# The place of the expert tile in a step of an attention and expert kernel

## The chip, the cores and the metric

The kernel runs on one core of a Trainium2 chip. The metric is the time of one execution on the device in microseconds; lower is better.

## What is computed

The reference takes x of 4 x 1024 tokens with 128 channels and normalises it (xn). Two branches read xn, and the result is x + attention(xn) + experts(xn).

```python
x = x + positions                                   # attention, 16 heads of 8
logits = einsum('bhqd,bhkd->bhqk', Q, K) / scale * scale_matrix
out = einsum('bhqk,bhkd->bhqd', softmax(logits), V) @ Wo.T + bo
...
mask = top-2 of softmax(xt @ gate_w + gate_b)       # experts, 8 of them
h1 = relu(einsum('th,ehf->etf', xt, w1) + b1)       # 128 -> 512
out = einsum('eth,te->th', einsum('etf,efh->eth', h1, w2) + b2, mask)
```

All is in float32. The attention branch ends with a residual and a layer norm of its own.

## The kernel before, in words

**Windows and steps.** Attention runs in NW = 32 windows, each for four heads of one batch and half of the queries (512). A window has 8 steps (t = 0 to 7), one for each tile of 128 keys. In a step PE computes four tiles of logits (u = 0 to 3, `logits`, L694, keys on partitions, 512 queries in the columns), ACT exponentiates each from its PSUM bank into `probs` (L1047), and PE multiplies the four of the step before with V (`product`, L705, with one column of ones for the sums, accumulated in bank 6 over the window). The exponent needs each query's maximum. It is computed two windows ahead: each step also has two items, of two matmuls each (`max_half`, L659, banks 0 to 3), and DVE reduces each item (L1306). In step 1 PE turns the maxima of the window after this one (`turn_max`, L675) into bank 2, ACT copies them out (`take_turned`, L1002), and the second item of that step, which needs banks 2 and 3, waits for the copy (`max_wait` with `turned=3`, L648). POOL splits them into parts and SP stores these into the rows of `QS` (L481).

**The expert tiles.** The router's work is done ahead: tokens are placed into 72 blocks of 128 slots, three a window, in windows 6 to 29 (`FFN_FIRST`, `FFN_WINDOWS` = 24). A block needs two expert tiles. `hidden` (L730) is eight matmul passes from the first weights, which ACT reads with four activations of 128 columns with bias and relu (`take_hidden`, L1028). `results` (L742) is eight passes from the second weights and a transpose of the next block's tokens (L711), which ACT reads with one copy (`take_results`, L1039). The steps with an expert tile are `FFN_STEPS` = 0, 1, 2, 4, 5, 6: hidden in steps 0, 2 and 5, results in 1, 4 and 6. Steps 3 and 7 have none. Window 5 has a single transpose in its step 7 (`first_turn`). POOL adds the bias to a block's results, scatters them and loads the weights of the block one window on (`place_results`, L1528 and L1531; `load_weights`, L1519).

**What sets the order.** Each engine runs its instructions in the order in which the program has them; between engines there are semaphores. `pair` (L759) writes PE's order of a window by hand. A step is: item 2t with logits 0 and 1 between its halves, in step 1 the turned maxima, the expert tile, item 2t + 1 with logits 2 and 3, the product of the step before. `exponentials` (L1041) writes ACT's: exponentials 0 and 1, the expert tile's, exponentials 2 and 3; in step 0 the window's sums after exponential 3 (L1008), in step 1 the turned maxima after exponential 1.

**The banks.** Logits tiles and expert tiles share three banks (`NARROW` = 4, 5, 7), taken in turn: tile n of a window has bank n modulo 3, and PE may write it when ACT has read tile n - 3, which it learns from the semaphore `tile_out`, counted up by each tile read. `logits_tile` (L282) and `ffn_tile` (L286) give n for both kinds, and the two orders above have to fit them:

```python
pe.wait_ge(tile_out, first_tile(w) + (n + 1 - back + CREDIT_EXP))    # back is 3
```

Each pair of a maximum's half and a logits tile uses different rows of the PE array, so its two matmuls run at the same time. The last two windows have no items and other banks (`WIDE`).

Of the kernel before, what the change touches and what calls it, by code (L numbers as in the profile page):

```python
# [27 lines left out]
NC = S // CH  # L28
U = 4
# [12 lines left out]
LEAD = 2  # L42
# [44 lines left out]
def build(nc, x, rby, wqT, bq, wkT, bk, wvT, bv, woT, bo, gamma, beta, gate_w, gate_b, w1, b1T, w2, b2T,  # L87
          ident_in, freq, pos, rank_in, out):
    with ExitStack() as whole:
# [159 lines left out]
        def head_at(n):  # L249

            return (UH + n) % U
# [4 lines left out]
        def item_at(i):  # L256

            return (i % 2) * (ITEMS // 2) + i // 2
# [19 lines left out]
        def first_tile(w):  # L278
            return (w * (STEPS * U) + len(TURN_STEPS) * (w >= FFN_FIRST)
                    + FFN_TILES * min(max(w - FFN_FIRST, 0), FFN_WINDOWS))  # L280

        def logits_tile(t, u, steps):  # L282

            return t * U + u + sum(step < t or step == t and u >= NC for step in steps)

        def ffn_tile(k, steps):  # L286

            return steps[k] * U + NC + k

        def banks_back(steps):  # L290


            return len(NARROW) if (STEPS * U + len(steps)) % len(NARROW) == 0 else 2
# [4 lines left out]
        def logits_bank(t, u, wide, steps):  # L298
            return bank[:, WIDE[u], :] if wide else tile_bank(logits_tile(t, u, steps))
# [44 lines left out]
        with ExitStack() as two:  # L344
# [91 lines left out]
            with nc.Block() as block:  # L436
# [138 lines left out]
                def _(pe):  # L575
                    mm, turned = nc.tensor.matmul, nc.tensor.transpose
# [65 lines left out]
                    def max_wait(i, v, turned=None):  # L642

                        if i == 0:
                            pe.wait_ge(unit_in, (v >> 1) * (LOADS * 16) + (LOADS * 16 + CREDIT_UNIT))
                        if i == turned:

                            pe.wait_ge(maxT_ready, v + CREDIT_TURNED)  # L648

                        pe.wait_ge(item_read, v * ITEMS + (i - 1 + CREDIT_ITEM))  # L650

                    def max_half(i, at, c):

                        n = item_at(i)
                        h, r = n // (ITEMS // 2), n % (ITEMS // 2)
                        rows = slice(h * HB, h * HB + KR)
                        q = at * HALF + r * P
                        k = (at >> 1) * UC + r // (CH // P) * S + c * CH
                        last = mm(bank[:, 2 * (i % 2) + c, :], QS[rows, q:q + P], KS[rows, k:k + CH], start=True, stop=True)  # L659
                        if c == NC - 1:  # L660
                            last.then_inc(item_ready, 1)
# [7 lines left out]
                    def turn_max(v, items):  # L669


                        pe.wait_ge(max_ready, v + 1)
                        if items:
                            pe.wait_ge(item_read, (v + 1) * ITEMS + (items + CREDIT_ITEM))
                        nc.tensor.transpose(bank[0:ITEMS, TURNED, 0:P], neg_max[:], ident[:]).then_inc(max_turned, 1)  # L675

                    def logits(w, at, t, u, steps, wide=False, after=(), after_narrow=False):


                        if t == 0 and u == 0:  # L680

                            pe.wait_ge(max_in, w * (MAXES * 16) + (MAXES * 16 + CREDIT_MAX))

                        n = logits_tile(t, u, steps)
                        if wide:
                            back = 2 if after_narrow and t == 0 else U
                        else:
                            back = banks_back(after) if n < 2 else len(NARROW)
                        pe.wait_ge(tile_out, first_tile(w) + (n + 1 - back + CREDIT_EXP))
                        head = head_at(u)  # L690
                        rows = slice((head // UH) * HB, (head // UH) * HB + KR2)
                        k = (at >> 1) * UC + (head % UH) * S + t * P
                        q = at * HALF + (head % UH) * CH
                        mm(logits_bank(t, u, wide, steps), KS[rows, k:k + P], QS[rows, q:q + CH],  # L694
                           start=True, stop=True).then_inc(tile_ready, 1)
# [63 lines left out]
                    def pair(w, at, steps=(), after=(), i=None, ahead=True, items=True, turn=True, tail_of=None):  # L759


                        ahead_at = (at + LEAD) % (2 * RING)
                        form = dict(steps=steps, after=after, wide=not items, after_narrow=turn)
                        if not items and turn:

                            pe.wait_ge(item_read, NW * ITEMS + CREDIT_ITEM)
                        def last_product(t):
                            if t:
                                product(w, t - 1, steps)
                            elif w:  # L770
                                product(w - 1, STEPS - 1, after)

                        for t in range(STEPS):
                            if items:
                                max_wait(2 * t, w + LEAD)
                            for c in range(NC):
                                if items:
                                    max_half(2 * t, ahead_at, c)
                                logits(w, at, t, c, **form)
                            if turn and t == 1:  # L780
                                turn_max(w + (LEAD - 1), 2 if items else 0)
                            if tail_of is not None and t == PROJECT_STEP:
                                pe.wait_ge(item_read, (w + LEAD) * ITEMS + (2 * t + CREDIT_ITEM))
                                project(tail_of)
                                pe.wait_ge(proj_read, tail_of + 1)
                            if t in steps:
                                n = steps.index(t)
                                if i is None:
                                    first_turn(w)
                                elif n % 2 == 0:  # L790
                                    hidden(w, n // 2, i)
                                else:
                                    results(w, n // 2, i, ahead or n // 2 < IN_WINDOW - 1)
                            if items:
                                max_wait(2 * t + 1, w + LEAD, turned=3)
                            for c in range(NC):
                                if items:
                                    max_half(2 * t + 1, ahead_at, c)
                                logits(w, at, t, NC + c, **form)
                            last_product(t)  # L800

                    def window(w, tail_of=None):

# [74 lines left out]
                    for w in range(NW - LEAD, NW):  # L878
                        pair(w, w % (2 * RING), after=steps_of(w - 1), items=False, turn=w == NW - LEAD)
# [14 lines left out]
                def _(act):  # L894
# [146 lines left out]
                    def exponentials(w, steps=(), i=None, ahead=True, wide=False, turn=True, project_of=None):  # L1041
                        for t in range(STEPS):

                            act.wait_ge(av_done, w * STEPS + (t - 1 + CREDIT_AV))
                            for u in range(U):
                                act.wait_ge(tile_ready, first_tile(w) + (logits_tile(t, u, steps) + 1))
                                nc.scalar.activation(probs[:, t % 2, u, :], logits_bank(t, u, wide, steps),  # L1047
                                                     ACT.Exp).then_inc(tile_out, 1)
                                if t == 0 and u == U - 1 and w:
                                    take_sums(w - 1)  # L1050
                                if turn and t == 1 and u == 1:
                                    take_turned(w + (LEAD - 1))
                                if project_of is not None and t == PROJECT_STEP and u == 1:
                                    take_projection(project_of)
                                if t in steps and u == NC - 1:
                                    n = steps.index(t)
                                    if i is None:
                                        take_turn(w)
                                    elif n % 2 == 0:
                                        take_hidden(w, n // 2)  # L1060
                                    else:
                                        take_results(w, n // 2, i, ahead or n // 2 < IN_WINDOW - 1)
# [655 lines left out]
```

## Time and profile before

| | us |
|---|---|
| median of 3 runs | 950.78 |
| lowest and highest | 950.3, 952.18 |
| profiled execution, its own time | 950.41 |
| its span | 948.6 |
| PE busy | 826.4 (87%) |
| VectorE busy | 739.7 (78%) |
| ScalarE busy | 689.6 (73%) |
| GpSimd busy | 443.7 (47%) |
| DMA | 103.69 MB, 109 GB/s mean |

The profile is one execution. Its span runs from the first to the last instruction; the execution's own time has some microseconds more around it. Busy time is that in which at least one instruction of an engine runs. Matmuls overlap on PE and their ends are modelled, so their starts are what to read.

### The profile page before, as it was taken

The numbers are of one execution on the slowest core, as the hardware profiler recorded it, in microseconds if no ns is written. First come the engines' busy times: TensorE is split into PE (matmuls) and PEld (weight loads), VectorE is DVE, ScalarE is ACT, GpSimd is POOL, SyncE is SP. The second block draws the span as 40 slices with busy tenths as digits, with TensorE's granted clock in tenths as the row PEclk, the third lists the DMA queues.
The fourth block names the chain that finished last, engine by engine and source line by source line (L and its number), as shares of the span: only waits on it lengthen the run. The fifth ranks groups of instructions, "written<-read, shape, count | busy, mean of one in ns | idle before, by whom it ended". The sixth has DMA issues, their size and how long they took to land.

```text
span 948.6 us, 16269 instructions
## 1 busy us (share of the span) xinstructions
PE 826.4 (87%) x5621; PEld 316.7 (33%) x5621; DVE 739.7 (78%) x849; ACT 689.6 (73%) x1491; POOL 443.7 (47%) x634
## 2 busy tenths in 40 slices
PE   1673859999999999999999999999999999999761
PEld 1551211111143433434344344433434334343111
DVE  7968888999977799687778797887777897876016
ACT  2221337888888888888888888888888887888670
POOL 4535647666244534455633535455535344464300
PEclk9765879999999999999999999999999999999785
DMA  8126534321242443334252634233333532230783
GB/s 290 65 67 192 119 91 131 90 80 58 64 143 74 129 135 116 105 96 134 64 155 70 179 97 132 74 117 111 111 97 103 166 103 90 68 114 12 98 126 107
DMA packets 69743, 103.69 MB, mean 109 GB/s; under 512 B 12654, under 2 KB 47598, under 8 KB 69534
## 3 DMA queue, kind: packets, MB, share of 16 engines
q0 software_dynamic: 22944, 55.77, 21.2%
q1 hardware_dynamic: 43914, 45.03, 16.3%
q10 hardware_dynamic: 2804, 1.85, 0.7%
q8 instruction: 46, 0.75, 0.3%
q14 instruction: 35, 0.29, 0.1%
HBM read 75.30 MB, written 31.02 MB: 112 GB/s over the span
## 4 chain that ended last, share of the span: by engine, by line
PE 33%; issue 20%; POOL 14%; DVE 11%; ACT 11%; DMA 8%; SPq 3%; ACTq 0%; POOLq 0%; DVEq 0%
PE bank L705 11%; PE bank L659 10%; ACT shared L1047 6%; PE bank L730 4%; DMA shared<-weight_rows,weight_row 4%; ACT shared L1028 4%; POOL shared L1519 3%; DVE row_max L1306 3%; PE bank L742 3%; PE bank L694 3%; POOL y_rows L1531 2%; SPq L481 2%; POOL shared L1528 1%; DMA y_rows<-shared 1%; POOL VS L1489 1%
## 5 line engine op out<-in xcount | busy, mean ns | idle before, releaser
L1306 DVE TENSOR_REDUCE row_max<-bank 128x1 f32<-128x1024 f32 x512 | 614.6, 1220 | 136.8 <-PE bank L659 132.6
L1047 ACT ACTIVATE shared<-bank 128x512 f32<-128x512 f32 x1024 | 541.5, 611 | 94.1 <-PE bank L694 88.9
L694 PE MATMUL bank<-QS,KS 51*128 51x512 bf16 x1024 | 320.7, 389 | 17.1 <-DMA QS<-max_parts 6.0
L659 PE MATMUL bank<-KS,QS 48*128 48x512 bf16 x1024 | 305.6, 388 | 29.8 <-DVE row_max L1306 18.0
L705 PE MATMUL bank<-shared,VS 128*32 128x512 f32 x2048 | 276.5, 612 | 0.7 <-ACT shared L1047 0.7
L659 PEld LDWEIGHTS bank<-KS,QS 48*128 48x128 bf16 x1024 | 60.3, 94 | 297.0 <-issue 141.8
L1489 POOL COPY VS<-V 128x32 f32<-128x32 f32 x128 | 25.9, 212 | 229.7 <-PE bank L705 229.5
L694 PEld LDWEIGHTS bank<-QS,KS 51*128 51x128 bf16 x1024 | 70.9, 94 | 94.3 <-ACT shared L1047 70.8
L1519 POOL DMA_INDIRECT shared<-weight_rows,weight_row x72 | 69.7, 968 | 45.8 <-DMA shared<-weight_rows,weight_row 31.7
L1028 ACT ACTIVATE shared<-bank,shared 128x128 f32<-128x128 f32 x288 | 82.4, 368 | 11.1 <-PE bank L730 11.1
L1531 POOL DMA_INDIRECT y_rows<-shared x72 | 73.1, 1015 | 29.7 <-POOL shared L1528 20.0
L742 PE MATMUL bank<-shared 128*128 128x128 f32 x576 | 83.2, 287 | 2.4
L730 PE MATMUL bank<-shared 128*128 128x128 f32 x576 | 83.4, 288 | 0.0
L730 PEld LDWEIGHTS bank<-shared 128*128 128x128 f32 x576 | 69.7, 191 | 28.1 <-issue 28.1
L742 PEld LDWEIGHTS bank<-shared 128*128 128x128 f32 x576 | 69.7, 191 | 21.4 <-ACT shared L1047 19.7
L1506 POOL DMA_INDIRECT slot_rows<-XN,slot x64 | 62.4, 974 | 26.3 <-issue 17.7
L705 PEld LDWEIGHTS bank<-shared,VS 128*32 128x32 f32 x2048 | 40.5, 108 | 92.6 <-issue 90.2
L1528 POOL TENSOR_TENSOR shared<-shared 128x128 f32<-128x128 f32 x72 | 32.5, 452 | 36.2 <-ACT shared L1039 35.8
L1400 DVE RECIPROCAL work<-work 128x512 f32<-128x512 f32 x2 | 6.7, 3348 | 47.2 <-DMA work<-attn_sums 47.2
L1039 ACT COPY shared<-bank 128x256 f32<-128x256 f32 x72 | 26.4, 366 | 15.2 <-PE bank L711 14.9
L589 PE MATMUL bank<-ident,XN 128*128 128x128 f32 x32 | 7.8, 423 | 24.6 <-DVE XN L1155 19.5
L919 ACT ACTIVATE q<-bank,bqk,coef 128x1024 f32<-128x1024 f32 x4 | 4.8, 1200 | 27.3 <-PE bank L610 22.9
(206 smaller groups left out, 528.9 us busy)
## 6 DMA issues: line engine op xcount, KB each, us to landing
slot_rows<-shared SPq DMA_DIRECT2D x1, 4644.0 KB, 14.3
shared<-slot_rows SPq DMA_DIRECT2D x24, 193.5 KB
attn_sums<-sums SPq DMA_DIRECT2D x128, 32.0 KB
X<-y_rows POOLq DMA_DIRECT2D x2, 2048.0 KB, 19.6
q_parts_rows<-parts SPq DMA_DIRECT2D x24, 128.0 KB
QS<-max_parts SPq DMA_DIRECT2D x192, 2.0 KB
work<-attn_sums SPq DMA_DIRECT2D x6, 512.0 KB, 5.5
KS<-k_parts_rows SPq DMA_DIRECT2D x31, 96.0 KB
```

Source lines behind the costliest of these rows:

```text
L659: last = mm(bank[:, 2 * (i % 2) + c, :], QS[rows, q:q + P], KS[rows, k:k + CH], start=True, stop=True)
L694: mm(logits_bank(t, u, wide, steps), KS[rows, k:k + P], QS[rows, q:q + CH], start=True, stop=True).then_inc(tile_ready, 1)
L705: last = mm(bank[32 * u:32 * u + 32, 6, :], VS[:, t, u, :], probs[:, t % 2, turn_of(u), :], start=(t == 0), stop=(t == STEPS - 1))
L730: last = mm(tile_bank(n)[:, m * BLOCK:(m + 1) * BLOCK], WB[:, k, m * P:(m + 1) * P], YX[:, place(i, k, 1), BLOCK:2 * BLOCK], start=True, s ...
L742: last = mm(to[:, 0:D], HID[:, m, :], WB[:, k, F + m * D:F + (m + 1) * D], start=m == 0, stop=m == FT - 1)
L1028: last = nc.scalar.activation(HID[:, m, :], tile_bank(n)[:, m * BLOCK:(m + 1) * BLOCK], ACT.Relu, bias=WB[:, k, B1_AT + m:B1_AT + m + 1])
L1047: nc.scalar.activation(probs[:, t % 2, u, :], logits_bank(t, u, wide, steps), ACT.Exp).then_inc(tile_out, 1)
L1306: v_.tensor_reduce(row_max[:, half, n:n + 1], two_banks(2 * (i % 2)), AX_X, ALU.max).then_inc(item_read, 1)
L1506: pool.indirect_dma_start(out=slot_rows, out_offset=bass.IndirectOffsetOnAxis(ap=slot[:, s, t:t + 1], axis=0), in_=XN[:, t, :], in_offset= ...
L1519: pool.indirect_dma_start(out=WB[:, j % IN_WINDOW, :], out_offset=None, in_=weight_rows, in_offset=bass.IndirectOffsetOnAxis(ap=weight_row ...
L1528: ch.link(tt(rows, rows, WB[:, k, B2_AT:B2_AT + D], ALU.add))
L1531: pool.indirect_dma_start(out=y_rows, out_offset=bass.IndirectOffsetOnAxis(ap=XR[:, i % 4, k, D:D + 1].bitcast(U32), axis=0), in_=rows, in ...
```

## The change

On PE, the expert tile of a step is issued after both pairs of logits and the product of the step before, as the step's last work. On ACT, its activations or copy stand behind the step's fourth exponential. The numbers of the tiles, and so their banks and the counts that are waited for, follow the new order. `first_turn` of window 5 moves in the same way.

```diff
--- before.py
+++ after.py
@@ -281,11 +281,11 @@
 
         def logits_tile(t, u, steps):
 
-            return t * U + u + sum(step < t or step == t and u >= NC for step in steps)
+            return t * U + u + sum(step < t for step in steps)
 
         def ffn_tile(k, steps):
 
-            return steps[k] * U + NC + k
+            return (steps[k] + 1) * U + k
 
         def banks_back(steps):
 
@@ -783,6 +783,13 @@
                                 pe.wait_ge(item_read, (w + LEAD) * ITEMS + (2 * t + CREDIT_ITEM))
                                 project(tail_of)
                                 pe.wait_ge(proj_read, tail_of + 1)
+                            if items:
+                                max_wait(2 * t + 1, w + LEAD, turned=3)
+                            for c in range(NC):
+                                if items:
+                                    max_half(2 * t + 1, ahead_at, c)
+                                logits(w, at, t, NC + c, **form)
+                            last_product(t)
                             if t in steps:
                                 n = steps.index(t)
                                 if i is None:
@@ -791,13 +798,6 @@
                                     hidden(w, n // 2, i)
                                 else:
                                     results(w, n // 2, i, ahead or n // 2 < IN_WINDOW - 1)
-                            if items:
-                                max_wait(2 * t + 1, w + LEAD, turned=3)
-                            for c in range(NC):
-                                if items:
-                                    max_half(2 * t + 1, ahead_at, c)
-                                logits(w, at, t, NC + c, **form)
-                            last_product(t)
 
                     def window(w, tail_of=None):
 
@@ -1052,7 +1052,7 @@
                                     take_turned(w + (LEAD - 1))
                                 if project_of is not None and t == PROJECT_STEP and u == 1:
                                     take_projection(project_of)
-                                if t in steps and u == NC - 1:
+                                if t in steps and u == U - 1:
                                     n = steps.index(t)
                                     if i is None:
                                         take_turn(w)
```

## Rows read from the trace of the kernel before

**Rows 1.** The page, part 2: TensorE's granted clock in 40 slices.

```profile
PEclk9765879999999999999999999999999999999785
```

**Rows 2.** Busy us of one expert window: PE, PEld, DVE, ACT, POOL; clock, DMA share, GB/s.

```profile
416.64:441.68 25.04, 24.48 (x180) 9.79 (x181) 19.83 (x18) 21.31 (x50) 17.32 (x32) 1.00 0.41 125
```

**Rows 3.** Line L1039, ScalarE's copy of the results tiles: count, durations, first and last.

```profile
L1039 ACT COPY shared<-bank x72: 266/372/373, 268.9 to 868.9; 128x256 f32<-128x256 f32 x71, 128x128 f32<-128x128 f32 x1
```

**Rows 4.** Timeline of PE, steps 2 to 4 of that window: start, us, instruction.

```profile
423.62 0.39 PE L659 MATMUL bank<-KS,QS 48*128 48x512 bf16 x1
...
424.15 1.16 PE L730 MATMUL bank<-shared 128*128 128x128 f32 x8
425.24 0.39 PE L659 MATMUL bank<-KS,QS 48*128 48x512 bf16 x1
...
426.77 0.39 PE L659 MATMUL bank<-KS,QS 48*128 48x512 bf16 x1
...
428.01 0.39 PE L694 MATMUL bank<-QS,KS 51*128 51x512 bf16 x1
428.32 1.06 PE L705 MATMUL bank<-shared,VS 128*32 128x512 f32 x8
429.32 0.39 PE L659 MATMUL bank<-KS,QS 48*128 48x512 bf16 x1
...
429.86 1.16 PE L742 MATMUL bank<-shared 128*128 128x128 f32 x8
...
431.06 0.39 PE L659 MATMUL bank<-KS,QS 48*128 48x512 bf16 x1
```

**Rows 5.** Timeline of PE, step 7 and the next window's first row.

```profile
439.23 0.39 PE L694 MATMUL bank<-QS,KS 51*128 51x512 bf16 x1
...
440.37 0.39 PE L694 MATMUL bank<-QS,KS 51*128 51x512 bf16 x1
...
441.68 0.39 PE L659 MATMUL bank<-KS,QS 48*128 48x512 bf16 x1
```

**Rows 6.** Timeline of ACT: steps 2 to 4, and steps 0 and 1 of the next window.

```profile
425.35 1.14 ACT L1028 ACTIVATE shared<-bank,shared 128x128 f32<-128x128 f32 x4 [0.15 <-PE bank L730]
426.36 3.05 ACT L1047 ACTIVATE shared<-bank 128x512 f32<-128x512 f32 x6
...
431.16 0.37 ACT L1039 COPY shared<-bank 128x256 f32<-128x256 f32 x1 [0.26 <-PE bank L711]
...
445.85 1.14 ACT L1047 ACTIVATE shared<-bank 128x512 f32<-128x512 f32 x2
446.82 0.24 ACT L1002 COPY maxT<-bank 16x128 f32<-16x128 f32 x1
```

**Rows 7.** The page, part 5: the exponentials, busy us, mean ns, idle before.

```profile
L1047 ACT ACTIVATE shared<-bank 128x512 f32<-128x512 f32 x1024 | 541.5, 611 | 94.1 <-PE bank L694 88.9
```

**Rows 8.** Timeline of PE: the window's first row, and step 1 of the next window.

```profile
416.57 0.39 PE L659 MATMUL bank<-KS,QS 48*128 48x512 bf16 x1
...
447.11 0.39 PE L659 MATMUL bank<-KS,QS 48*128 48x512 bf16 x1 [0.26 <-ACT maxT L1002]
...
448.64 0.39 PE L659 MATMUL bank<-KS,QS 48*128 48x512 bf16 x1
```

**Rows 9.** Busy time and granted clock in three stretches; columns as in rows 2.

```profile
873.30:876.70 3.40, 2.64 (x13) 0.58 (x14) 0.24 (x2) 2.37 (x5) 0.18 (x2) 0.95 0.00 0
876.70:883.50 6.80, 6.80 (x27) 0.87 (x27) 0.00 (x0) 4.73 (x10) 6.49 (x6) 0.52 0.09 29
...
204.10:207.50 3.40, 2.47 (x19) 0.62 (x20) 2.44 (x3) 2.40 (x7) 1.58 (x3) 1.00 0.31 96
```

**Rows 10.** Timeline of PE: a wait before the expert windows, and a stretch at low clock.

```profile
205.30 0.39 PE L659 MATMUL bank<-KS,QS 48*128 48x512 bf16 x1 [0.91 <-DVE row_max L1306]
...
881.44 1.91 PE L705 MATMUL bank<-shared,VS 128*32 128x512 f32 x8
883.28 0.61 PE L694 MATMUL bank<-QS,KS 51*128 51x512 bf16 x4
```

## The prediction

> **What bounds the kernel now.** I read the granted clock first [rows 1]: it is at full level from the first expert window to the last. Then one window in the middle of the expert phase by engine [rows 2]: in 25.04 us PE is busy 24.48, ACT 21.31, DVE 19.83, so PE is first and ACT close behind. The expert tiles are counted by the row of L1039 [rows 3]: 72 result tiles and so 72 hidden tiles, six in each of 24 windows (6 to 29), from about 264 to 873 us. Last the timelines of PE and ACT through that window, where the step lengths are.
>
> A step is a chain through two engines. Call the time at which its first pair (a maximum's matmul and l0, the logits of u = 0) starts 0. Two pairs take 0.53 from the first's start to that of other work behind them (423.62 to 424.15), of which 0.31 follow the start of the second (428.01, 428.32): 0.22 a pair. The next step starts 1.00 after the product's start [rows 4]. A hidden tile takes 1.09 (424.15 to 425.24) and results with the transpose 1.20 (429.86 to 431.06) [rows 4]. Unhindered, a step would take 4 x 0.22 + 0.09 + 1.00 = 1.97. But the tiles go round three banks, and l3 needs the bank three tiles back. Where an expert tile stands between the pairs, that is l1's bank. Where none does, it is l0's, and PE must wait until ACT has read l0. Step 7, which has no expert tile, shows it: l0 at 439.23, l3 only at 440.37, the next step at 441.68 [rows 5]. So l3 starts at 1.14 where 0.66 was its turn, and the step takes 2.45. Step 3, likewise without one, takes 2.55 (426.77 to 429.32) [rows 4].
>
> **The change, part by part.** It moves the expert tile behind l3 and the product on PE, and behind the exponential of l3 on ACT. It adds and removes no instruction. The rotation of banks now reads l0 l1 l2 l3 F, so three things follow, in every step that has a tile F.
>
> 1. *l3 waits for l0's exponential.* All such steps become like step 7: 2.45 before their expert tile. Today the tile's 1.09 to 1.20 covers this. The reader can check that no other bank helps: l3 minus three is l0.
>
> 2. *F's release.* The next step's l2 needs F's bank. After a hidden tile PE starts the next step at 425.24, ACT starts the four activations at 425.35 and ends them at 426.49, its next exponential starts at 426.36 [rows 4, 6]: release at 1.25 of the next step, first exponential at 1.12. So l0's exponential, 0.61 long [rows 7], ends at 1.73, l3 starts at 1.78, the product at 2.09, and the step takes 3.09, not 2.45. After results the copy runs 431.16 to 431.53, 0.10 to 0.47 behind the step's start [rows 6], and l0's exponential could not have started before 0.48 anyway: 2.45 stays.
>
> 3. *The turned maxima.* In step 1 the second maximum waits until ACT has copied the turned maxima, which stands behind the step's first two exponentials. From the start of the first to the release are 447.11 - 445.85 = 1.26 [rows 6, 8]. Today the results tile's matmuls cover most of this wait; PE still stands 0.26 [rows 8]. Now F of step 0 delays the exponentials to 1.12, the second half starts at 2.38, and from it to the next step are 448.64 - 447.11 = 1.53 [rows 8]: 3.91, then results.
>
> A window then is: step 0 2.45 + 1.09 = 3.54; step 1 3.91 + 1.20 = 5.11; step 2 3.54; step 3, after a hidden tile, 3.09; step 4 2.45 + 1.20 = 3.65; step 5 3.54; step 6 3.09 + 1.20 = 4.29; step 7 2.45. Sum 29.21. Today it is 441.68 - 416.57 = 25.11 [rows 5, 8]. The difference, 4.10, times 24 is 98 us.
>
> What else is moved: ACT's copy of the sums in step 0 now comes ahead of F, in a pause while PE computes F, so nothing. F issues no DMA of its own. POOL's bias add, scatter and weight load follow the results tile, later by up to the 2 us by which it moves back; the weights are due in the next window, over 15 us on, so nothing; if that cover went, each late load would hold PE and everything behind it. SP's queue is passed nowhere: it waits for sums and maxima, which keep their order. DVE's work of 19.8 us fits into 29; its two reductions of a step now follow one another, but a step is never shorter than 2.45. The single transpose of window 5 moves by under 0.5 us: nothing.
>
> The one boundary not in the trace is product to hidden or results. A product is followed by a pair after 1.00 [rows 4]. Cheaper bound: the 0.09 by which a pair followed by fp32 work is longer than pair to pair, and 0.02 of slack, -0.11 on 144 tiles, -16 us. Dearer bound: an expert tile's first share of 1.09 / 8 = 0.14, exposed as well, +20 us. I take 1.00, the nearest row.
>
> At steps that change kind of matmul, the rows show that extra 0.09. An expert step today changes kind four times (pairs, F, pairs, product), then three times. The Trainium skill, TensorEngine Tiling, Key Properties, says that a change of tiling mode drains the engine, which speaks for this change. By that rule alone the sum would be 144 x 0.09 = 13 us less than today, 937; by the banks it is 98 more.
>
> **The clock.** The sum so far holds the full clock. In step 1 PE now stands from 0.53 or so (0.2 of it the maxima's transpose) to 2.38, once a window, and in steps 3 and 6 some 0.6 before l2 and 0.3 before l3. What do rows say of such waits? At 205.30 PE had waited 0.91, between full steps, and the clock stayed 1.00 [rows 9, 10]. Around 873 to 876.7 it waited 0.6 twice with half the pairs; the record has 2.64 us busy in 3.40, and then the clock was 0.52 for 6.8 us [rows 9]. PE's busy time doesn't rank the two, as ends are modelled; the new wait, some 1.65, is longer than either. So I expect falls to 1.2 GHz. How many is my choice: 14 of 24, over half for the length of the wait, not all since [rows 9] show that a wait can be survived. A product at that level takes 883.28 - 881.44 = 1.84 instead of 1.00 [rows 10]; as ACT's shares of the chain don't stretch, I take 1.6 for the whole chain, and 6.8 us of it then lose 6.8 x (1 - 1 / 1.6) = 2.5 us. 14 x 2.5 = 35 us, with 0 and 24 x 2.5 = 60 as bounds. The Trainium skill, TensorE: Matmul & The Clock Gate, on a second failure mode of its gate, says that short idles of PE between groups while banks are cycled can make the clock swing between its levels. By that rule the time is 1084, without it 1049.
>
> **Sum.** The profiled execution took 950.4 us (span 948.6 and 1.8 around it), 0.4 under the median of 950.8. 950.4 + 98 + 35 = 1083; I give 1084 against the median.
>
> **The rivals.**
> - *The waits, but no fall of the clock*: 950.8 + 98 = 1049. For it: 205.30, and the clock at 1.00 through all of the steps of 2.45 before window 6. Against it: the length of the new wait. Chance 0.30.
> - *The clock stays low for most of the phase*, since after a fall the next wait comes before it has recovered. Each product then costs 0.84 more and each expert tile some 0.9: 8 x 0.84 + 6 x 0.9 = 12 a window, less what the waits absorb. For half of the windows 1049 + 12 x 12 = 1190. Against it: 6.8 us at the end were enough [rows 9]. Chance 0.06.
> - *Only l3's wait comes*, and ACT has made good the rest before l2 asks for F's bank: all steps 2.45, 8 x 2.45 + 3 x 1.09 + 3 x 1.20 = 26.5 a window, 1.4 more than today, 984. It decides if F's activations can start over 0.6 us earlier than in [rows 6]; they can't before PE has ended. Chance 0.07.
> - *Faster*: ACT has read l0 when PE asks for l3, at 0.66 of the step. Then the pairs stand together without a wait and each expert step has one change of kind less: 937. It decides at 0.66 against the 1.14 of step 7; only an exponential that started before the matmul ended would do it. Chance 0.03.
> - *Nothing changes*, because the order of the two halves is hidden by DVE: it has 5 us of slack a window [rows 2]. Chance 0.01.
>
> **How the numbers follow.** The likeliest case, waits and some falls, has the rest, 0.53. Its own range is 1049 + 15 to 1049 + 60. The boundary's bounds are -16 and +20. With the case of no fall, and only part of its cheaper bound, the range is 1038 to 1113; outside are the last four rivals (0.17) and little of the first two. All but the faster and the equal case are slower by far more than 0.2%, which is about what a measurement of this kernel can tell from no change: faster 0.03, same 0.01, slower 0.96.
>
> **What would show it.** Right: an expert step's l3 1.14 behind its l0, with ACT as releaser; l2 0.6 late after hidden tiles; expert windows near 29.2 us at full clock; steps 0 to 7 near the lengths above; PE's wait in step 1 at the maxima, released by ACT's copy; in the row of the granted clock eights and nines mixed between 264 and 970 us; before window 6 and after window 29 no difference. Wrong: expert windows under 27 us (a wait hidden), a clock of 1.00 throughout (the first rival), or POOL's or a DMA's late weights as releaser of L730.

## The result

The kernel after takes 1071.7 us (median of four runs, 1063.77 to 1073.95), the kernel before 951.34 in the same comparison: a ratio of 1.1249 over all runs (1.1265 by the two medians), 95% interval 1.1221 to 1.1277. The profiled execution took 1072.51 us with a span of 1070.7, so 122.1 us more than the span of before. The single runs lie further apart than those of before (10 us against 2).

First busy time and granted clock (columns as in rows 2) of one plain expert window, of a stretch at low clock, and of the whole expert phase:

```profile
325.39:354.65 29.26, 26.13 (x184) 10.35 (x180) 19.02 (x18) 21.51 (x50) 12.94 (x18) 1.00 0.47 140
454.50:457.90 3.40, 3.40 (x17) 2.13 (x16) 0.59 (x2) 1.20 (x3) 0.94 (x3) 0.50 0.56 189
...
265.10:997.00 731.90, 650.32 (x4364) 263.76 (x4363) 484.01 (x486) 520.33 (x1181) 289.51 (x466) 0.97 0.30 90
```

The window is 29.26 us long where today's [rows 2] is 25.04, at full clock. PE has the same instructions in it (four of the 184 records are the end of the product before), and ACT and DVE are about as busy as they were (21.51 and 19.02 us, where [rows 2] have 21.31 and 19.83). So the window grew by waits. That PE's busy time reads 26.13 for 24.48 I put down to the modelled ends of matmuls, which reach into pauses. The phase has a clock of 0.97 in the mean, and the second line shows why: stretches of 3.4 us at half clock. There are 13 in the phase. The page's row of 40 slices doesn't show them, a slice being 27 us long:

```profile
PEclk9767879999999999999999999999999999999885
```

PE's timeline from step 0 to step 3 of window 8:

```profile
325.39 0.39 PE L659 MATMUL bank<-KS,QS 48*128 48x512 bf16 x1
...
326.54 0.39 PE L694 MATMUL bank<-QS,KS 51*128 51x512 bf16 x1
326.85 1.06 PE L705 MATMUL bank<-shared,VS 128*32 128x512 f32 x8
327.85 1.16 PE L730 MATMUL bank<-shared 128*128 128x128 f32 x8
328.94 0.39 PE L659 MATMUL bank<-KS,QS 48*128 48x512 bf16 x1
...
329.48 0.28 PE L675 MATMUL bank<-ident,neg_max 128*16 128x128 f32 x1
331.31 0.39 PE L659 MATMUL bank<-KS,QS 48*128 48x512 bf16 x1 [1.56 <-ACT maxT L1002]
...
332.84 1.16 PE L742 MATMUL bank<-shared 128*128 128x128 f32 x8
...
334.04 0.39 PE L659 MATMUL bank<-KS,QS 48*128 48x512 bf16 x1
...
335.18 0.39 PE L694 MATMUL bank<-QS,KS 51*128 51x512 bf16 x1
...
337.59 0.39 PE L659 MATMUL bank<-KS,QS 48*128 48x512 bf16 x1
...
338.89 0.39 PE L694 MATMUL bank<-QS,KS 51*128 51x512 bf16 x1 [0.48 <-ACT shared L1028]
...
339.38 0.39 PE L694 MATMUL bank<-QS,KS 51*128 51x512 bf16 x1
339.69 1.06 PE L705 MATMUL bank<-shared,VS 128*32 128x512 f32 x8
```

The first step answers to rows 5: l0 of step 0 at 325.39, l3 at 326.54 (1.15 later), the product at 326.85, its end at 327.85, and there the hidden tile, which is what the change moved. The hidden tile takes 1.09, then step 1 begins at 328.94. Its two pairs of logits are as ever, the maxima are turned at 329.48, and then PE stands 1.56 us until the copy is out: 331.31, which is 2.37 of the step. Product, results and transpose follow back to back. Step 2 (334.04) has l3 at 1.14 again. Step 3 (337.59) comes behind a hidden tile, its l2 starts at 1.30 of the step and names ACT's read of the hidden tile (L1028) as what it waited for. Its l3 starts at 1.79.

The same stretch on ACT:

```profile
329.04 1.14 ACT L1028 ACTIVATE shared<-bank,shared 128x128 f32<-128x128 f32 x4 [0.47 <-PE bank L730]
330.06 1.10 ACT L1047 ACTIVATE shared<-bank 128x512 f32<-128x512 f32 x2
331.01 0.24 ACT L1002 COPY maxT<-bank 16x128 f32<-16x128 f32 x1
...
337.69 1.14 ACT L1028 ACTIVATE shared<-bank,shared 128x128 f32<-128x128 f32 x4 [1.10 <-PE bank L730]
338.71 2.08 ACT L1047 ACTIVATE shared<-bank 128x512 f32<-128x512 f32 x4
```

The four activations of the hidden tile start at 329.04, 0.10 behind step 1's start, as in rows 6, but the next exponential, l0's, starts at 330.06, and the maxima's copy behind two of them at 331.01. Step 3's l3 follows l0's exponential, too: that starts at 338.71, is 0.61 long, and l3 starts at 339.38. ACT itself had stood idle 0.47 us ahead of the activations, 1.10 ahead of those at 337.69: it waits for the tile that the product holds up, and then PE waits for ACT.

The lengths of a plain window's steps, worked out from the product's starts (from the start of one step's product to that of the next step's, with what lies between), in us:

| from step to step | 0-1 | 1-2 | 2-3 | 3-4 | 4-5 | 5-6 | 6-7 | 7-0 | window |
|---|---|---|---|---|---|---|---|---|---|
| before | 3.80 | 3.16 | 2.55 | 3.27 | 3.16 | 3.48 | 2.46 | 3.16 | 25.03 |
| after, full clock | 4.99 | 3.66 | 4.19 | 2.46 | 3.66 | 4.19 | 3.66 | 2.46 | 29.26 |

Windows 6 to 29 take 731.9 us after (the last line of the first block) and 609.6 before, at full clock throughout:

```profile
265.76:875.36 609.60, 591.93 (x4357) 239.65 (x4355) 490.87 (x485) 516.98 (x1179) 289.66 (x466) 1.00 0.36 108
```

24 x (29.26 - 25.03) = 101.5 of the 122.3 are waits at full clock. The rest, 20.8, goes with the falls of the clock: from one window's copy of the maxima to the next one's, the 13 windows with a fall are together 20.4 us longer than their like without. (Three windows, in which a batch ends, are 2.8 longer than plain ones in both kernels alike.) PE in a window in which it fell (window 12, step 1, behind a wait of 1.56 us as above):

```profile
453.29 1.06 PE L705 MATMUL bank<-shared,VS 128*32 128x512 f32 x8
454.29 1.93 PE L742 MATMUL bank<-shared 128*128 128x128 f32 x8
456.01 0.42 PE L711 MATMUL bank<-ident,shared 128*128 128x128 f32 x1
456.36 0.60 PE L659 MATMUL bank<-KS,QS 48*128 48x512 bf16 x1
```

The product still has full speed (1.00), and the results tile that starts at 454.29 takes 1.72 to its transpose where 1.00 is usual. That window is 30.42 us long, 1.16 more than a plain one; others lose up to 2.0. All 24 windows have this wait of 1.55 or 1.56 us, and each of the 13 falls begins 0.4 to 1.8 us behind the end of one.

### The profile page after: what moved, and what is told of

The parts are those of the page before. It is cut to its first block, busy times and chain, and to the rows that moved or that the text cites. A ratio compares the mean times of both kernels' runs of the same rounds, so it can differ in the third digit from the quotient of the medians.

```text
span 1070.7 us, 16269 instructions
## 1 busy us (share of the span) xinstructions
PE 887.3 (83%) x5621; PEld 340.6 (32%) x5621; DVE 731.9 (68%) x849; ACT 692.4 (65%) x1491; POOL 443.5 (41%) x634
## 4 chain that ended last, share of the span: by engine, by line
PE 57%; ACT 19%; DVE 11%; issue 5%; DMA 2%; SPq 2%; POOL 2%; ACTq 0%; POOLq 0%; DVEq 0%
PE bank L705 22%; ACT shared L1047 10%; PE bank L659 10%; PE bank L742 8%; PE bank L730 7%; PE bank L694 7%; ACT shared L1028 6%; DVE row_max L1306 3%; ACT shared L1039 2%; SPq L481 1%; PE bank L711 1%; DMA attn_sums<-sums 1%; PE bank L597 1%; DVE shared L1273 1%; DVE work L1400 1%
## 5 line engine op out<-in xcount | busy, mean ns | idle before, releaser
L1306 DVE TENSOR_REDUCE row_max<-bank 128x1 f32<-128x1024 f32 x512 | 606.0, 1219 | 266.4 <-PE bank L659 262.9
L1047 ACT ACTIVATE shared<-bank 128x512 f32<-128x512 f32 x1024 | 532.6, 608 | 67.6 <-PE bank L694 64.3
L694 PE MATMUL bank<-QS,KS 51*128 51x512 bf16 x1024 | 334.3, 394 | 50.7 <-ACT shared L1028 23.0
L659 PE MATMUL bank<-KS,QS 48*128 48x512 bf16 x1024 | 297.5, 391 | 62.6 <-ACT maxT L1002 38.0
L705 PE MATMUL bank<-shared,VS 128*32 128x512 f32 x2048 | 284.1, 628 | 0.7 <-ACT shared L1047 0.7
L659 PEld LDWEIGHTS bank<-KS,QS 48*128 48x128 bf16 x1024 | 69.0, 95 | 233.4 <-DVE row_max L1306 105.3
L694 PEld LDWEIGHTS bank<-QS,KS 51*128 51x128 bf16 x1024 | 74.7, 94 | 197.7 <-ACT shared L1047 119.8
L1028 ACT ACTIVATE shared<-bank,shared 128x128 f32<-128x128 f32 x288 | 82.3, 368 | 64.2 <-PE bank L730 62.0
L742 PEld LDWEIGHTS bank<-shared 128*128 128x128 f32 x576 | 78.9, 213 | 66.8 <-ACT shared L1047 66.8
L1039 ACT COPY shared<-bank 128x256 f32<-128x256 f32 x72 | 26.7, 371 | 107.0 <-PE bank L711 105.9
L742 PE MATMUL bank<-shared 128*128 128x128 f32 x576 | 93.4, 311 | 0.0
L730 PEld LDWEIGHTS bank<-shared 128*128 128x128 f32 x576 | 69.7, 191 | 60.4 <-ACT shared L1047 58.7
L730 PE MATMUL bank<-shared 128*128 128x128 f32 x576 | 83.4, 288 | 0.0
```

The costliest lines, as they stand in the source:

```text
L705: last = mm(bank[32 * u:32 * u + 32, 6, :], VS[:, t, u, :], probs[:, t % 2, turn_of(u), :], start=(t == 0), stop=(t == STEPS - 1))
L730: last = mm(tile_bank(n)[:, m * BLOCK:(m + 1) * BLOCK], WB[:, k, m * P:(m + 1) * P], YX[:, place(i, k, 1), BLOCK:2 * BLOCK], start=True, s ...
L742: last = mm(to[:, 0:D], HID[:, m, :], WB[:, k, F + m * D:F + (m + 1) * D], start=m == 0, stop=m == FT - 1)
L1028: last = nc.scalar.activation(HID[:, m, :], tile_bank(n)[:, m * BLOCK:(m + 1) * BLOCK], ACT.Relu, bias=WB[:, k, B1_AT + m:B1_AT + m + 1])
L1039: nc.scalar.copy(YX[:, place(i, k), cols], tile_bank(n)[:, cols]).then_inc(tile_out, 1)
L1306: v_.tensor_reduce(row_max[:, half, n:n + 1], two_banks(2 * (i % 2)), AX_X, ALU.max).then_inc(item_read, 1)
```

## The experiments

Theory T: three waits (l3 for l0's exponential; l2 for the hidden tile's bank, and with it l0's late exponential; step 1's second item for the maxima's copy) and a clock that falls because of the last. Rivals: one of these alone is the cost, or the order on PE as such, or the clock by the phase's lower activity.

**Half of the change each.** The expert tiles of one kind stay between the pairs. A function names the kind that moves (1 for results, 0 for hidden), and the orders of PE and ACT follow it:

```diff
+        def is_late(n):
+            return n % 2 == 1
...
-            return t * U + u + sum(step < t for step in steps)
+            return t * U + u + sum(step < t or step == t and u >= NC and not is_late(n) for n, step in enumerate(steps))
...
-            return (steps[k] + 1) * U + k
+            return ((steps[k] + 1) * U if is_late(k) else steps[k] * U + NC) + k
```

Results only, said ahead of it:

> Only the results tiles (steps 1, 4, 6) stand at the step's end, hidden tiles between the pairs as before. Theory: steps 4 and 6 grow to 3.65 by l3's wait, step 1 (with its results) by 1.2 because nothing covers the turned maxima's copy: window 25.0 + 1.8 = 26.8, 993 us; with the clock falling in some windows in step 1's wait of 1.6 us, up to 1010. Rival (late release of hidden tiles is the whole cost): no change, 951.

Measured: 1005.08 us, ratio 1.0561 (1.0544 to 1.0579). A plain window is 26.89, 1.86 more than before (1.8 was expected), and in eight windows the clock fell. PE's row of step 1, in a plain window (lines stand three lower in this kernel):

```profile
324.88 0.39 PE L662 MATMUL bank<-KS,QS 48*128 48x512 bf16 x1 [1.41 <-ACT maxT L1013]
```

The wait of 1.41 us is there though the hidden tile of step 0 stands in its old place: it is the results tile that used to cover it. Six of the eight falls came behind such a wait. The other two came behind a shorter one, 1.19 us with 0.16 ahead of the turned maxima, as here, where the low clock begins at 379.6:

```profile
378.85 0.39 PE L662 MATMUL bank<-KS,QS 48*128 48x512 bf16 x1 [1.19 <-ACT maxT L1013]
```

Hidden only:

> Only the hidden tiles (steps 0, 2, 5) stand at the step's end. Theory: three steps 0.4 longer by l3's wait, the steps behind them 0.1 to 0.6 longer by the late release: window 25.0 + 2.5 = 27.5, 1010 us, no falls of the clock as no wait is over 0.8 us. Together with the results alone (42 us without falls) it should give the change's 101 us of waits. Rival (the turned maxima's wait is the main cost, and the clock with it): under 980.

Measured: 1014.73 us, ratio 1.0672 (1.0654 to 1.0689), window 27.66, no fall of the clock. 1.86 + 2.63 = 4.49 a window against 4.23 for the whole change: the halves add up within 0.3. As both halves cost, neither the turned maxima's copy nor the hidden tiles' late release is the whole cost. Nor is l3's wait: of the 1.86 us of the first half, 1.15 are the wait in step 1 (1.41, where [rows 8] have 0.26).

**The expert tile ahead of the product.** Both pairs, the expert tile, the product; on ACT the sums' copy goes behind the expert tile's, since it now waits for a later product.

```diff
-                            last_product(t)
                             if t in steps:
...
+                            last_product(t)
```

> The expert tile stands behind both pairs, but ahead of the product, which then lies between the tile and the next step; the window's sums on ScalarE go behind the tile. Theory (three waits): l3's wait for l0's exponential stays (2.46 a step), the late release of a hidden tile's bank goes, since the activations now run beside the product, and step 1's wait for the turned maxima shrinks to some 1.2 us. Window 27.4 us at full clock, no falls, about 1010 us. Rival (the bank of l3 costs nothing, it is the hidden tile's late release alone): window near 25.3, about 960. Rival (the bank of l3 alone costs, release hidden anyway): as after, window 29.3, near 1070.

Measured: 1031.32 us, ratio 1.0844 (1.0825 to 1.0862), window 28.32, no fall in the expert windows. Faster than after, as T has it, but 0.9 a window more than T's 27.4. PE, one step with a hidden tile, and ACT's exponentials in it:

```profile
329.62 0.39 PE L659 MATMUL bank<-KS,QS 48*128 48x512 bf16 x1
...
330.76 0.39 PE L694 MATMUL bank<-QS,KS 51*128 51x512 bf16 x1
331.25 1.16 PE L730 MATMUL bank<-shared 128*128 128x128 f32 x8
332.33 1.07 PE L705 MATMUL bank<-shared,VS 128*32 128x512 f32 x8
333.33 0.39 PE L659 MATMUL bank<-KS,QS 48*128 48x512 bf16 x1
```

```profile
330.11 2.07 ACT L1047 ACTIVATE shared<-bank 128x512 f32<-128x512 f32 x4 [1.01 <-PE bank L694]
```

l0 starts at 329.62, l3 at 330.76, and the hidden tile at 331.25, not at 0.31 behind l3 (331.07). It needs the bank three tiles back too, which is l1's, and l1's exponential ends 0.49 behind l0's. So the tile starts at 1.63, and 1.63 + 1.09 + 1.00 = 3.72 is the step. I had left out the moved tile's own bank. In the kernel after the product covers that.

**The read made shorter.** One activation of 512 columns without bias in place of four, in both kernels. It leaves out the bias b1 of the experts' first layer.

```diff
-                        for m in range(FT):
-                            last = nc.scalar.activation(HID[:, m, :], tile_bank(n)[:, m * BLOCK:(m + 1) * BLOCK], ACT.Relu,
-                                                        bias=WB[:, k, B1_AT + m:B1_AT + m + 1])
+                        last = nc.scalar.activation(HID.rearrange("p t s -> p (t s)"), tile_bank(n), ACT.Relu)
```

> The kernel after, with the hidden tile read by one activation of 512 columns without its bias in place of four of 128 with it (the bias b1 is left out). The read falls from 1.14 to some 0.6 us. Theory (late release): steps behind a hidden tile 3.09 -> 2.56, step 1 from 3.92 -> 3.39: window 29.3 -> 27.7, 1013 us and fewer falls of the clock, since step 1's wait is 1.15 us. Rival (the order of the expert tile behind the product costs by PE's time alone): under 5 us less than after, 1066.

> The kernel before with the same single activation without bias (b1 is left out). Theory: there the read is mostly beside the second pair and the product; only steps 1, 3 and 6 have waits on ScalarE, 0.3, 0.1 and 0.2: window 25.0 -> 24.4, 936 us. So the same half microsecond is worth over twice as much in the kernel after. Rival (ScalarE bounds both alike): 12 windows' worth each, the same gain of 35 us or more in both.

Measured: after 1014.52 us, window 27.65 (27.7 expected), no fall in the phase; before 936.00 us, ratio 0.985 (0.9834 to 0.9866), window 24.34. The half microsecond saved at each of 72 tiles is worth 57 us in the one kernel, some 20 of them the clock, and 15 us in the other. So the read of the hidden tile lies on PE's path after the change, and mostly did not before.

**The wait split, to test the clock.** The kernel after with the maxima turned in step 2, behind a results tile, in place of step 1, behind a hidden one.

```diff
-                            if turn and t == 1:
-                                turn_max(w + (LEAD - 1), 2 if items else 0)
+                            if turn and t == 2:
+                                turn_max(w + (LEAD - 1), 4 if items else 0)
```

(and the same step in the wait of the second item and on ACT)

> The kernel after, with the maxima turned, copied and waited for in step 2 in place of step 1. Theory (step 1's long wait makes the clock fall): step 1 loses 0.8, step 2 gains 0.8, the window stays 29.2 to 29.3 at full clock, no wait is over 1.3 us, the clock doesn't fall: 1052 us, 20 less than after. Rival (the clock falls by the phase's lower activity altogether): falls stay, 1065 to 1075.

Measured: 1054.57 us, ratio 1.1087 (1.1069 to 1.1106), runs from 1053.4 to 1055.7, window 29.30, no fall in the phase. The window at full clock is that of the kernel after (29.26), and 17 us are gone with the falls. So it is the one long wait that makes the clock fall, and not that PE is less busy in the phase altogether. PE's waits for the maxima's copy between 270 and 900 us (total, times, longest), of after, of this kernel and of the kernel after with the short read:

```profile
PE bank L659 <- ACT maxT L1002: 32.7, 21, 1.6
```

```profile
PE bank L659 <- ACT maxT L1002: 20.7, 22, 0.9
```

```profile
PE bank L659 <- ACT maxT L1002: 23.8, 23, 1.0
```

With the longest at 1.6 the clock fell 13 times, with 1.4 (results only) eight times, with 1.1 (the expert tile ahead of the product), 1.0 and 0.9 never. The two profiled executions lie 17.8 us apart, less than the 20.4 that the falls cost, as this kernel's own windows are together some 2.6 us longer (29.30, and four of 29.6 to 29.8).

**Something else between the pairs.** The kernel after, with the product between the pairs in steps 0 to 6 of an expert window:

```diff
+                            between = len(steps) > 1 and t != STEPS - 1
+                            if between:
+                                last_product(t)
                             if items:
                                 max_wait(2 * t + 1, w + LEAD, turned=3)
...
-                            last_product(t)
+                            if not between:
+                                last_product(t)
```

> The kernel after (expert tile last), with the product moved between the two pairs in the steps 0 to 6 of the expert windows. Theory (something must stand between the pairs while l0 is read, the expert tile or the product): l3's wait goes, the release is covered by the product too, left are step 1's wait for the turned maxima (0.7) and step 4's wait of the product for the exponentials of step 3 (0.6): window 25.3, 958 us, no falls. Rival (the expert tile at the end costs wherever the product is, since ScalarE reads it late): over 1030.

Measured: 967.48 us, ratio 1.0178 (1.0161 to 1.0195), window 25.73, no fall. 104 of the 120 us are back with the expert tile still last: its place at the end costs at most the 16 us that are left, and the bare junction of the pairs is what costs. PE in step 1:

```profile
319.30 1.06 PE L705 MATMUL bank<-shared,VS 128*32 128x512 f32 x8
321.06 0.39 PE L659 MATMUL bank<-KS,QS 48*128 48x512 bf16 x1 [0.69 <-ACT maxT L1006]
```

The product follows the first pairs at once, and PE then stands 0.69 us for the maxima's copy, as expected. The window is 0.4 over what I had worked out. Step 6, a results tile behind a hidden one, shows half of it:

```profile
335.19 0.39 PE L659 MATMUL bank<-KS,QS 48*128 48x512 bf16 x1
...
336.98 0.39 PE L694 MATMUL bank<-QS,KS 51*128 51x512 bf16 x1
337.47 1.16 PE L742 MATMUL bank<-shared 128*128 128x128 f32 x8
```

The results tile could start 0.31 behind l3, at 337.29, and starts at 337.47, 2.28 into the step: again the bank of l1, whose exponential is the second behind the hidden tile's activations (1.12 + 0.49 + 0.61 = 2.22).

The same with the maxima turned in step 2:

> The kernel after with the product between the pairs in steps 0 to 6 and the maxima turned in step 2. Theory: step 1's wait for the maxima's copy (0.7 us) goes, in step 2 the product covers it: window 25.73 -> 25.0, 951 us, no slower than before although the expert tile stands last. Rival (GpSimd's work comes later by the later maxima and is late in the batches' ends): over 960, with single windows longer by microseconds.

Measured: 958.88 us, ratio 1.0094 (1.0074 to 1.0115). The window is 25.33, not 25.0, and it is 25.33 in nearly every window, so the rival of a late GpSimd does not hold either. The gain of 0.4 is smaller than the 0.7 of the wait. PE in step 1 shows where the rest went:

```profile
317.94 0.39 PE L659 MATMUL bank<-KS,QS 48*128 48x512 bf16 x1
...
320.37 1.16 PE L742 MATMUL bank<-shared 128*128 128x128 f32 x8
```

The results tile starts 2.43 into the step, and the hidden tile of step 0 in this kernel 2.07 into its own (314.78 to 316.85). So with the maxima gone, 0.36 are lost to ACT again: the step stands behind a hidden tile, as step 6 above, and the read of l1's bank ends at 320.32.

**Versions of the kernel before.** If steps without an expert tile lose 0.5 at l3, a product between their pairs should win that back:

```diff
+                            between = len(steps) > 1 and t in (3, 7)
+                            if between:
+                                last_product(t)
...
-                            last_product(t)
+                            if not between:
+                                last_product(t)
```

> The kernel before, with the product between the two pairs in the expert windows' steps 3 and 7, the only ones without an expert tile there. Theory (l3's wait for l0's exponential is what such steps lose): step 3 with the next 0.27 shorter, step 7 0.4: window 25.03 -> 24.4, 935 us. Rival (VectorE's two reductions of 2.45 set these steps, as before window 6): no change, 951. Second rival (the product now waits for the step before's last exponential): 951 to 960.

Measured: 968.87 us, ratio 1.0192 (1.0179 to 1.0206), window 25.77: slower than before, not faster. PE in step 7 and the step behind it:

```profile
312.07 0.39 PE L659 MATMUL bank<-KS,QS 48*128 48x512 bf16 x1
...
312.60 1.06 PE L705 MATMUL bank<-shared,VS 128*32 128x512 f32 x8
313.60 0.39 PE L659 MATMUL bank<-KS,QS 48*128 48x512 bf16 x1
...
314.08 0.37 PE L659 MATMUL bank<-KS,QS 48*128 48x512 bf16 x1
314.77 0.37 PE L694 MATMUL bank<-QS,KS 51*128 51x512 bf16 x1 [0.32 <-ACT shared L1051]
...
315.17 0.39 PE L694 MATMUL bank<-QS,KS 51*128 51x512 bf16 x1
315.49 1.16 PE L730 MATMUL bank<-shared 128*128 128x128 f32 x8
```

Inside step 7 (312.07) all went as planned: product at 312.60, second pair at 313.60. But then nothing stands between that pair and the next step's first, at 314.08, and its l0 waits until 314.77, its l1 until 315.17, for the banks of l2 and l3. The wait has moved from the middle of the step to its end and grown. A step has two junctions of pairs, in its middle and at its end, and each needs about a tile's worth of other work; the product can cover one of them, the expert tile the other. Steps 3 and 7 have one cover for two. The kernel after has two, and puts both at the same junction.

The next two move the turned maxima as in the diff further up, but in the kernel before, to step 4 and to step 2.

> The kernel before, with the maxima turned in step 4 in place of step 1. Theory: step 1's wait for the copy (0.3 to 0.5) goes, step 4 has the results tile to cover it and grows by 0.17 for the transpose: window 25.03 -> 24.9, 947 us. Rival (the turned maxima come too late for the next window): slower than 955.

Measured: 978.51 us, ratio 1.0303 (1.0283 to 1.0323). Plain windows are 24.89, as worked out. But the three in which GpSimd also finishes a batch are 34.7, 34.0 and 30.9 (27.8 in the kernel before), and four more are 1.7 to 4.5 longer than a plain one. The clock fell four times, during or right behind waits of 1.72, 2.83, 1.93 and 3.27 us; with three more, of 1.87, 2.23 and 2.81, it did not. PE's projection of window 10, and on GpSimd the split of the maxima and the multiplication that PE waited for:

```profile
394.22 3.12 PE L755 MATMUL bank<-wo,work 128*128 128x128 f32 x13 [2.83 <-POOL work L1559]
```

```profile
382.11 0.45 POOL L1498 TENSOR_TENSOR max_parts<-maxT,zeros 16x128 bf16<-16x128 f32 x1 [7.64 <-ACT maxT L1002]
...
391.72 2.35 POOL L1559 TENSOR_TENSOR work<-work 128x1024 f32<-128x1024 f32 x1
```

In the kernel before this multiplication starts at 381.92; some 4 of the 9.8 us between had been lost already before this window. GpSimd splits the turned maxima ahead of its other work of the window; copied three steps later, they hold back the queue behind them: it stood 7.64 us for them at 382.11, and not at all in the kernel before. In window 13 the next link shows: a hidden tile waits 1.9 us for its weights' DMA, which GpSimd issues. So the rival is half right: something is late, but it is the queue behind the maxima, not they.

> The kernel before, with the maxima turned in step 2 in place of step 1. Theory: as in step 4, the plain window falls to 24.9, but GpSimd gets its maxima 3 us later in place of 10, which it can bear: 947 us. Rival (any delay of GpSimd's queue reaches the batches' ends): single windows longer as with step 4, 955 or more.

Measured: 944.86 us, ratio 0.9942 (0.9927 to 0.9956): 0.6% faster than the kernel before, and the interval is clear of 1. The window is 24.79. PE in step 2 of it:

```profile
344.47 0.28 PE L675 MATMUL bank<-ident,neg_max 128*16 128x128 f32 x1
344.58 1.10 PE L730 MATMUL bank<-shared 128*128 128x128 f32 x8
345.69 0.39 PE L659 MATMUL bank<-KS,QS 48*128 48x512 bf16 x1
```

The maxima are turned at 344.47, the hidden tile's eight passes run to 345.69, and the second item starts there without a wait. One step later GpSimd's queue can bear.

Both together, the product between the pairs in steps 3 and 7 and the maxima in step 2:

> The kernel before with both: the product between the pairs in steps 3 and 7 of the expert windows, the maxima turned in step 2. Theory: the gains add, window 24.3, 932 us. Rival (GpSimd late): between 935 and 945.

Measured: 964.3 us, ratio 1.0138 (1.0117 to 1.0159), window 25.50: the loss of the product between the pairs less the gain of the turned maxima.

## Why the prediction was right, and where it was off

It forecast 1084 and slower; measured are 1071.7.

*l3's wait*: 2.45 a step expected, 2.46 measured in steps 3-4 and 7-0, and l3 is 1.14 or 1.15 behind l0 in steps 0, 2, 4, 5 and 7. *F's release*: 1.25 and 1.12 expected, 1.24 and 1.12 found, step 3 3.10 long from its start to its product's end where 3.09 was forecast. *The turned maxima*: second item at 2.38 expected, 2.37 found. *The boundary between product and expert tile*, of which no row of before told: 1.00 taken, 1.00 found (326.85 to 327.85); of the bounds from -16 to +20 us nothing was needed. So a window of 29.21 was forecast and 29.26 measured.

*The difference of waits*, 98 us, came out at 101.5. The term was mis-sized in its base: of the window that I took for today's, steps 7-0 are 0.08 longer than in others, 25.11 where the plain one is 25.03, and the new one is 0.05 over the forecast: 24 x 0.13 = 3.

*The clock* was the step that missed. The number of falls, 14, was chosen and not worked out; that it was 13 in the profiled execution is luck, as the runs of after lie 10 us apart, six falls' worth. And a fall lasts 3.4 us here, not the 6.8 of rows 9, and costs 1.6 us (20.8 / 13), not 2.5: 21 us in place of 35. The row behind it came from a stretch without maxima, where PE had less to do; that this is why it lasted longer is my reading and was not tried. That falls come from the long wait was argued; the kernel with the maxima in step 2 shows it, with 17 us. The Trainium skill, TensorE: Matmul & The Clock Gate, in its section on a second failure mode, has short idles between groups make the clock swing. The traces agree for idles of 1.2 us and more; behind those of up to 1.1 us the clock stayed at its full level in the expert windows of every run. I also expected the falls in the page's row of the clock, where they can't be seen.

*What was costed at nothing.* The sums' copy is indeed beside the hidden tile (327.98 to 328.57 on ACT, and PE does not wait for it). No late weights: PE waits for no DMA between 270 and 900 us. Window 5's single transpose moved by 1.9 us, not under 0.5 (it starts 0.53 into step 7 before, 2.46 after); the step became 0.2 us shorter, so it did cost nothing. The Trainium skill, TensorEngine Tiling, Key Properties, with its draining at a change of mode, would have given 937: by [rows 4] and the timeline above a change of kind costs the same 0.09 after as before, so the saved one is in the sum, but the banks decide.

*The rivals.* "No fall" would have been 1049; the kernel with the maxima in step 2 is nearly that case and took 1054.6. "Only l3's wait" (984), "faster" and "nothing changes" fell with the rows above, and "the clock stays low" with falls that lasted 3.4 us each.

## What to carry to other kernels

Work between two groups that share a small ring of banks is not filler: it is the time in which the reader empties the first group's bank. Before moving it, count for each tile which tile is one ring back, and when that one's read ends; then ask of every junction what covers it. And where one wait on PE grows, look for the clock: here a wait of 1.6 us cost as much again where the clock fell behind it. No run here has a larger ring (all eight banks are in use), so what a fourth bank would give back is not shown.

## What the runs showed of the hardware that I had not expected

A single wait of PE, once in an expert window of 27 or 29 us, let the granted clock fall to half, each time for 3.4 us and with PE busy right after the wait. In the kernel after that came behind 13 of 24 waits of 1.56 us; with only the results last, behind six of 18 of 1.41, none of three of 1.33, and two of three of 1.19. Waits of up to 1.1 us never did it in the expert windows of any kernel here. The length of the wait alone does not decide: with the maxima turned in step 4, the clock fell during or behind four of seven waits of 1.7 to 3.3 us (there for up to 10.2 us). Which windows are hit seems to differ from run to run: the runs of after spread over 10 us, those of the kernel with the maxima in step 2, without falls, over 2.3. That the spread comes from the falls is not shown.
